# A perceiver block on one core: chunk 2 prepared in the prologue, a maximum of eight heads, and a bias for two chunks

## The chip, the cores and the metric

The kernel runs on one core of a Trainium2 chip. A core has TensorE (PE, matmuls into PSUM), VectorE (DVE), ScalarE (ACT), GpSimd (POOL) and the queue engine SP, which here only issues DMAs. The metric is device time of one execution in microseconds, the median of the runs. All work is float32; the large matmuls take float32r operands, and each number is split into a rounded part (hi) and the rest (lo), so that a product is made of three matmuls (hi x hi, lo x hi, hi x lo).

## The reference

128 tokens `x` of width 256 attend to 12544 context rows with 16 heads of 16; then a gated recurrent mixer and a feed-forward part made of butterfly stages follow. Only the first line concerns the change:

```
x = x + xattn(layernorm(x), ctx, ctx, Wq, bq, Wk, bk, Wv, bv, Wo, bo)   # softmax(q k^T / 4) v, 16 heads
x = x + mixer(layernorm(x), ...)
x = x + ffn(layernorm(x), ...)
```

The softmax is computed with one shift for all heads, queries and keys: exp(s - top/4), where `top` is a maximum of raw scores from the beginning of the context. The sums are compared with a limit (1e20) and a least value (1e-10) at the end; were they outside, a slow path with exact maxima would be run instead.

## The kernel before

The context is cut into 49 chunks of 256 keys. For a chunk, SP loads `raw`, ACT rounds it to `c_hi`, DVE makes `c_lo` (L888). PE projects K into `k_ps` (`project_k`, L438, 12 matmuls of 128x256) and V into `v_ps` (`project_v`, L455, 12). ACT rounds `k_hi` (L716), DVE makes `k_lo` (L894), and three DMAs spread these into `k_stack`, where every head has rows of its own: two for `k_hi`, one for `k_lo`. For chunk 0 ACT issues the two copies of `k_hi`, for all others SP does (`stack_k`). `q_stack` is filled once by six DMAs. `score` (L469) makes four groups of scores for a chunk, four matmuls each: i = 0, 1 are the first 128 keys, heads 0 to 7 and 8 to 15; i = 2, 3 the other 128 keys. They alternate between two PSUM tiles, `scores0` and `scores1`, and ACT's exponential (L733; L734 with a bias) frees a tile again. `weigh` (L484, 64 matmuls a chunk) adds probs x V into `acc`.

Each engine runs a list of its own, in the order of the code, and waits on semaphores. `over_chunks` writes the same `step` for every engine: chunk 0 in line, chunks 1 to 44 in a loop of two per pass, the last four in line. `step(k)` of PE is: scores 0 and 1 of chunk k, K of chunk k+2, scores 2 and 3, V of chunk k+2, weighing of chunk k. ACT ends its step with `c_hi` of chunk k+4, SP loads chunk k+4 in it and stacks chunk k+2. `raw`, `c_hi`, `c_lo`, `k_hi`, `k_lo`, `k_stack` have two buffers each, by the parity of the chunk.

What comes ahead of that is the prologue. PE is kept busy by `warm_up`, then makes Q, K(0), K(1), V(0), the scores 0 and 1 of chunk 0, and V(1). DVE reduces these two score tiles (all 16 heads, L975) to `top` and `top_row` (L977); PE turns `top_row` (L574), DVE reduces it to one number (L979), PE spreads this over all partitions (L577), DVE makes of it `shift` (L983, the bias) and `neg_max` (L984, rows for `q_stack`). Chunk 0 is exponentiated with the bias. For the chunks after it the shift is inside the scores: a row of ones in `k_stack` meets the `neg_max` rows in `q_stack`, which SP loads (`load_shift`, L258) after chunk 0's last scores, and for which PE waits at the end of `step(0)`. Only behind the shift does DVE make `c_lo` of chunk 2, which K(2) in `step(0)` needs.

GpSimd computes the butterflies of the feed-forward weights beside all this; it begins after chunk 1's stack has landed.

Of the kernel before, what the change touches and what calls it, by code (L numbers as in the profile page):

```python
# [25 lines left out]
P = 128  # L26
# [6 lines left out]
TK = 128  # L33
# [23 lines left out]
def perceiver_block(nc: bass.Bass, A):  # L57
    with ExitStack() as ctx:
        def sb(name, shape, dt=F32):
            return ctx.enter_context(nc.sbuf_tensor(name, shape, dt))  # L60
# [31 lines left out]
        c_hi = [sb(f"c_hi{i}", [P, DC, CK], F32R) for i in range(2)]  # L92
        c_lo = [sb(f"c_lo{i}", [P, DC, CK], F32R) for i in range(2)]
# [7 lines left out]
        top = sb("top", [P, 2])  # L101
# [166 lines left out]
        class Chunk:  # L268
# [47 lines left out]
        def _(sp):  # L316
# [33 lines left out]
            for t in range(CT):  # L350
                sp.dma_start(bv2[:, t, :], row_on_all("bv")).then_inc(wv_in, 16)
            sp.wait_ge(stacks_set, 1)
# [5 lines left out]
            load_context(peeled(2))  # L358
            sp.wait_ge(stacks_set, 2)
            stack_k(peeled(1))  # L360
            load_context(peeled(3))
            for i in range(2):
                sp.dma_start(up_y[i][:, :], A["w_exp"][i]).then_inc(up_in, 16)
            load_context(peeled(4))
            sp.wait_ge(rows_ready, 1)
            sp.wait_ge(scored, 4)
            load_shift(shift_in)
# [62 lines left out]
        def _(pe):  # L430
            def times_wk(par):

                terms = ((wk_hi, c_hi), (wk_lo, c_hi), (wk_hi, c_lo))
                for g in range(2):
                    n = 0
                    for w, c in terms:
                        for kc in range(DC):
                            last = pe.matmul(k_ps[par][:, g, :], w[:, kc, g * P:(g + 1) * P],  # L438
                                             c[par][:, kc, :], start=(n == 0), stop=(n == 5))
                            n += 1  # L440
                return last

            def project_k(k):
                pe.wait_ge(split, k.c + 1)
                wait_from(pe, k_lo_done, k.c - 1, k, 2)
                times_wk(k.par).then_inc(k_done, 1)

            def times_wv(par):

                terms = ((c_hi, wv_hi), (c_hi, wv_lo), (c_lo, wv_hi))  # L450
                for t in range(CT):
                    n = 0
                    for c, w in terms:
                        for kc in range(DC):
                            last = pe.matmul(v_ps[:, t, :], c[par][:, kc, t * TK:(t + 1) * TK],  # L455
                                             w[:, kc, :], start=(n == 0), stop=(n == 5))
                            n += 1
                return last

            def project_v(k):  # L460
                pe.wait_ge(split, k.c + 1)
                wait_from(pe, v_ready, k.c, k, 1)
                times_wv(k.par).then_inc(v_done, 1)
# [103 lines left out]
            project_v(peeled(0))  # L567
            pe.wait_ge(q_stacked, 16 * (STACK - 1) * Q_PARTS)
# [39 lines left out]
            def general():  # L608
                pe.wait_ge(g_shift_in, 32)
                with pe.Fori(0, NCH) as n:  # L610
                    pe.wait_ge(g_split, n + 1)
                    times_wk(0).then_inc(g_k, 1)
# [9 lines left out]
                with pe.Fori(0, NCH) as n:  # L622
                    pe.wait_ge(g_split, n + (NCH + 1))
                    times_wk(0).then_inc(g_k, 1)
# [87 lines left out]
        def _(act):  # L712
# [11 lines left out]
            def high_context(k):  # L724
                act.wait_ge(raw_in[k.par], 16 * k.nth)
                wait_from(act, k_done, k.c - 1, k, 2)
                wait_from(act, v_done, k.c - 1, k, 2)
                act.activation(c_hi[k.par][:, :, :], raw[k.par][:, :, :], ACT.Copy).then_inc(split_hi, 1)  # L728
# [30 lines left out]
            copy_k(act, k_hi, 2, 0, stacked[0])  # L759
            act.preload_act_table_set("exp_and_others")  # L760
            k_high(peeled(1))
            high_context(peeled(2))
            act.wait_ge(shift_ready, 1)

            def step(k):
                for i in range(4):
# [3 lines left out]
                    exp_scores(i, shift[:, 0:1] if k.number == 0 else None).then_inc(exped, 1)  # L770
                    if i == 0 and k.number == 0:
                        high_context(k.later(3))
                    if i == 1 and k.has(2):
                        k_high(k.later(2))
# [96 lines left out]
        def _(dve):  # L871
# [15 lines left out]
            def low_context(par):  # L887
                return dve.tensor_tensor(c_lo[par][:, :, :], raw[par][:, :, :], c_hi[par][:, :, :],  # L888
                                         ALU.subtract)
# [53 lines left out]
            def lower_context(k):  # L943
# [3 lines left out]
                low_context(k.par).then_inc(split, 1)  # L947
# [37 lines left out]
            lower_context(peeled(2))  # L985
# [51 lines left out]
            def general():  # L1037

                def split_next(nth):
# [3 lines left out]
                    low_context(0).then_inc(g_split, 1)  # L1043
# [284 lines left out]
```

## Time and profile before

| | us |
|---|---|
| median of 3 runs (395.99 to 397.75) | 396.18 |
| the profiled execution | 394.62 |
| its span, first to last instruction | 392.8 |
| PE busy in the span | 378.9 |
| DVE, ACT, POOL busy | 203.1, 273.6, 334.0 |

Busy time is summed over the span. PE's share of 96% is an average: the loop has another limit than the two ends. A wait is read from the idle time ahead of an instruction and from what released it, written as [idle <- releaser]. The chain of waits goes back from the last instruction, at each step to what released it.

### The profile page before, as it was taken

The numbers are of one execution on the slowest core, as the hardware profiler recorded it, in microseconds if no ns is written. First come the engines' busy times: TensorE is split into PE (matmuls) and PEld (weight loads), VectorE is DVE, ScalarE is ACT, GpSimd is POOL, SyncE is SP. The second block draws the span as 40 slices with busy tenths as digits, with TensorE's granted clock in tenths as the row PEclk, the third lists the DMA queues.
The fourth block names the chain that finished last, engine by engine and source line by source line (L and its number), as shares of the span: only waits on it lengthen the run. The fifth ranks groups of instructions, "written<-read, shape, count | busy, mean of one in ns | idle before, by whom it ended". The sixth has DMA issues, their size and how long they took to land.

```text
span 392.8 us, 13560 instructions
## 1 busy us (share of the span) xinstructions
PE 378.9 (96%) x5368; PEld 353.7 (90%) x5368; DVE 203.1 (52%) x300; ACT 273.6 (70%) x391; POOL 334.0 (85%) x243
## 2 busy tenths in 40 slices
PE   7689999999999999999999999999999999988987
PEld 5589999999999999999999999999999999866966
DVE  6643456335754473566455345554574454136873
ACT  4378686867778686867778686868778686754651
POOL 5259999999999999999999999999999999997000
DMA  6884766757747657674765739656665664892000
GB/s 180 302 306 163 272 215 242 289 166 264 267 160 251 208 190 187 231 282 161 264 201 199 281 117 303 220 205 176 227 248 195 232 228 147 260 398 101 0 3 13
DMA packets 36192, 82.06 MB, mean 209 GB/s; under 512 B 5393, under 2 KB 6817, under 8 KB 33105
## 3 DMA queue, kind: packets, MB, share of 16 engines
q1 hardware_dynamic: 32464, 59.10, 42.4%
q0 software_dynamic: 3424, 22.24, 17.0%
q10 hardware_dynamic: 288, 0.52, 0.4%
q8 instruction: 9, 0.15, 0.1%
q14 instruction: 7, 0.05, 0.0%
HBM read 42.78 MB, written 0.13 MB: 109 GB/s over the span
## 4 chain that ended last, share of the span: by engine, by line
PE 90%; DVE 6%; issue 1%; DMA 1%; ACT 1%; SPq 1%; DVEq 0%; ACTq 0%
PE scores L469 26%; PE acc L484 23%; PE k_ps L438 17%; PE v_ps L455 17%; PE acc L536 1%; DMA k_stack<-k_lo 1%; PE k_ps L706 1%; PE scores L669 1%; PE scores L699 1%; SPq L247 1%; DVE probs L1085 1%; DVE top L975 1%; ACT probs L733 1%; PE scores L508 1%; DVE xn_T L940 0%
## 5 line engine op out<-in xcount | busy, mean ns | idle before, releaser
L733 ACT ACTIVATE probs<-scores 128x1024 f32<-128x1024 f32 x192 | 186.2, 1027 | 76.6 <-PE scores L469 76.4
L469 PE MATMUL scores<-q_stack,k_stack 128*128 128x256 f32 x784 | 115.8, 290 | 3.1 <-ACT probs L733 1.6
L469 PEld LDWEIGHTS scores<-q_stack,k_stack 128*128 128x128 f32 x784 | 100.4, 188 | 13.7 <-issue 11.2
L1242 POOL TENSOR_TENSOR prod<-down_y,stage_w 128x1024 f32<-128x1024 f32 x40 | 97.0, 2450 | 1.0
L1242 POOL TENSOR_TENSOR prod<-up_y,stage_w 128x1024 f32<-128x1024 f32 x40 | 97.0, 2450 | 0.9
L484 PE MATMUL acc<-probs,v_sb 128*32 128x128 f32 x3136 | 95.8, 274 | 0.0
L888 DVE TENSOR_TENSOR c_lo<-raw,c_hi 128x512 fp32r<-128x512 f32 x49 | 93.2, 1902 | 0.6 <-ACT c_hi L728 0.4
L484 PEld LDWEIGHTS acc<-probs,v_sb 128*32 128x32 f32 x3136 | 82.6, 110 | 6.3
L906 DVE TENSOR_TENSOR v_sb<-v_ps,bv 128x512 f32<-128x512 f32 x49 | 33.8, 690 | 100.1 <-PE acc L484 100.0
L894 DVE SCALAR_TENSOR_TENSOR k_lo<-k_ps,bk,k_hi 128x256 fp32r<-128x256 f32 x98 | 42.8, 478 | 59.6 <-ACT k_hi L716 59.4
L1247 POOL TENSOR_TENSOR up_y<-prod 128x512 f32<-128x512 f32 x40 | 55.0, 1396 | 1.6
L1247 POOL TENSOR_TENSOR down_y<-prod 128x512 f32<-128x512 f32 x40 | 53.6, 1360 | 1.6
L716 ACT ACTIVATE k_hi<-k_ps,bk 128x256 fp32r<-128x256 f32 x98 | 41.1, 471 | 0.3 <-PE k_ps L438 0.3
L438 PE MATMUL k_ps<-c_hi,wk_hi 128*128 128x256 f32 x196 | 39.1, 281 | 1.8 <-DVE c_lo L888 1.8
L455 PE MATMUL v_ps<-wv_hi,c_hi 128*128 128x256 f32 x196 | 38.8, 280 | 0.7 <-DVE wv_lo L882 0.7
L438 PE MATMUL k_ps<-c_hi,wk_lo 128*128 128x256 f32 x196 | 39.0, 280 | 0.0
L438 PE MATMUL k_ps<-c_lo,wk_hi 128*128 128x256 f32 x196 | 38.7, 278 | 0.0
L455 PE MATMUL v_ps<-wv_lo,c_hi 128*128 128x256 f32 x196 | 38.6, 278 | 0.0
L455 PE MATMUL v_ps<-wv_hi,c_lo 128*128 128x256 f32 x196 | 38.4, 277 | 0.0
L728 ACT ACTIVATE c_hi<-raw 128x512 fp32r<-128x512 f32 x49 | 31.6, 644 | 8.9 <-DMA raw<-ctx_dram 8.7
L438 PEld LDWEIGHTS k_ps<-c_hi,wk_hi 128*128 128x128 f32 x196 | 29.9, 188 | 2.1 <-DVE c_lo L888 2.1
L455 PEld LDWEIGHTS v_ps<-wv_hi,c_hi 128*128 128x128 f32 x196 | 29.9, 188 | 0.9 <-DVE wv_lo L882 0.9
(161 smaller groups left out, 304.3 us busy)
## 6 DMA issues: line engine op xcount, KB each, us to landing
k_stack<-k_hi SPq DMA_DIRECT2D x96, 256.0 KB, 2.5
raw<-ctx_dram SPq DMA_DIRECT2D x49, 256.0 KB, 2.8
k_stack<-k_lo SPq DMA_DIRECT2D x49, 256.0 KB, 2.5
stage_w<-up_w_dram POOLq DMA_DIRECT2D x10, 1024.0 KB, 6.5
stage_w<-down_w_dram POOLq DMA_DIRECT2D x10, 1024.0 KB, 5.5
up_y<-w_exp_dram SPq DMA_DIRECT2D x2, 512.0 KB, 4.9
down_y<-w_con_dram POOLq DMA_DIRECT2D x2, 512.0 KB, 6.8
in_w<-in_w_dram SPq DMA_DIRECT2D x1, 1024.0 KB, 6.6
```

The lines of the kernel that those rows point to most:

```text
L438: last = pe.matmul(k_ps[par][:, g, :], w[:, kc, g * P:(g + 1) * P], c[par][:, kc, :], start=(n == 0), stop=(n == 5))
L455: last = pe.matmul(v_ps[:, t, :], c[par][:, kc, t * TK:(t + 1) * TK], w[:, kc, :], start=(n == 0), stop=(n == 5))
L469: last = pe.matmul(scores[i % 2][:, j * 2 * NQ:(j + 1) * 2 * NQ], k_stack[par][:, j, g, t * TK:(t + 1) * TK], q_stack[:, :, j, g, :], star ...
L484: last = pe.matmul(acc[32 * (h % 4):32 * (h % 4) + VW, 2 * g + h // 4, :], v_sb[par][:, t, 8 * g + h, :], probs[i][:, h, :], start=(begin ...
L716: last = act.activation(k_hi[par][:, g, :], k_ps[par][:, g, :], ACT.Identity, bias=bk[:, g:g + 1])
L728: act.activation(c_hi[k.par][:, :, :], raw[k.par][:, :, :], ACT.Copy).then_inc(split_hi, 1)
L733: return act.activation(to, ps, ACT.Exp, scale=DH ** -0.5)
L888: return dve.tensor_tensor(c_lo[par][:, :, :], raw[par][:, :, :], c_hi[par][:, :, :], ALU.subtract)
L894: last = dve.scalar_tensor_tensor(out=k_lo[par][:, g, :], in0=k_ps[par][:, g, :], scalar=bk[:, g:g + 1], in1=k_hi[par][:, g, :], op0=ALU.a ...
L906: return dve.tensor_tensor(v_sb[par][:, :, :, 0:DH].rearrange("p t h d -> p (t h) d"), v_ps[:, :, :].rearrange("p t (h d) -> p (t h) d", d ...
L1242: last = pool.tensor_tensor(prod[a][:, :], y[:, :], stage_w[n % 2][:, a, :], ALU.mult)
L1247: last = pool.tensor_tensor(y_v[:, :, a, :], p_v[:, :, 0, :], p_v[:, :, 1, :], ALU.add)
```

## The change

Five things are changed together.

1. `c_hi` and `c_lo` get a third buffer, used by chunk 2 alone (`part`), and `peeled(2)`'s context is loaded by SP ahead of the `q_stack` copies, rounded by ACT behind chunk 0's stack copies, and `c_lo` made by DVE behind `wv_lo`.
2. PE makes K(2) between V(0) and the first scores, and V(2) in `step(0)` between scores 2 and 3; ACT rounds `k_hi` of chunk 2 in the prologue.
3. The maximum is taken of `scores0` alone, that is heads 0 to 7 over the first 128 keys.
4. The bias is used for chunks 0 and 1. `load_shift` moves to SP's `step(1)`, behind chunk 1's last scores (`scored` 8 in place of 4); PE waits for it at the end of chunk 1.
5. `over_chunks` writes chunks 0, 1 and 2 in line and has one pass less.

```diff
-        c_hi = [sb(f"c_hi{i}", [P, DC, CK], F32R) for i in range(2)]
-        c_lo = [sb(f"c_lo{i}", [P, DC, CK], F32R) for i in range(2)]
+        c_hi = [sb(f"c_hi{i}", [P, DC, CK], F32R) for i in range(3)]
+        c_lo = [sb(f"c_lo{i}", [P, DC, CK], F32R) for i in range(3)]
...
+                self.part = 2 if number == 2 else par
...
-            step(peeled(0))
-            with eng.Fori(0, (NCH - 5) // 2) as n:
-                step(Chunk(2 * n + 1, 1, n + 1))
-                step(Chunk(2 * n + 2, 0, n + 2))
+            for c in range(3):
+                step(peeled(c))
+            with eng.Fori(0, (NCH - 7) // 2) as n:
+                step(Chunk(2 * n + 3, 1, n + 2))
+                step(Chunk(2 * n + 4, 0, n + 3))
...
+                if k.number == 1:
+                    sp.wait_ge(rows_ready, 1)
+                    sp.wait_ge(scored, 8)
+                    load_shift(shift_in)
                 if k.has(2):
                     stack_k(k.later(2))
...
-                if k.has(2):
+                if k.has(2) and k.number != 0:
                     project_k(k.later(2))
                 for i in (2, 3):
                     pe.wait_ge(exped, 4 * k.c + i - 1)
                     score(k, i)
-                if k.has(2):
+                    if k.number == 0 and i == 2:
+                        project_v(k.later(2))
+                if k.has(2) and k.number != 0:
                     project_v(k.later(2))
...
-                if k.number == 0:
+                if k.number == 1:
                     pe.wait_ge(shift_in, 16 * Q_PARTS)
...
+            lower_context(peeled(2))
+            v_out(peeled(0))
             k_low(peeled(1))
-            v_out(peeled(0))
-            for i in range(2):
-                dve.wait_ge(scored, i + 1)
-                last = dve.tensor_reduce(top[:, i:i + 1], scores[i][:, :], AX_X, ALU.max)
-            chain(last)
-            dve.tensor_reduce(top_row[:, :], top[:, :], AX_X, ALU.max).then_inc(max_read, 1)
+            dve.wait_ge(scored, 1)
+            dve.tensor_reduce(top_row[:, :], scores[0][:, :], AX_X, ALU.max).then_inc(max_read, 1)
...
-            lower_context(peeled(2))
```

PE from the end of V(0) on, before (the number behind a tile's name is its buffer):

```order
L455 MATMUL v_ps<-wv_hi,c_lo0 128x256 x2
L469 MATMUL scores0<-q_stack,k_stack0 128x256 [waits stacked0,q_lo_stacked,q_stacked]
L469 MATMUL scores0<-q_stack,k_stack0 128x256 x3
L469 MATMUL scores1<-q_stack,k_stack0 128x256 x4
L455 MATMUL v_ps<-wv_hi,c_hi1 128x256 [waits v_ready,split]
...
L574 MATMUL acc<-ident,top_row 1x128 [waits max_read]
L577 MATMUL acc<-top_all,one_row 128x1 [waits pool_const,top_ready]
L438 MATMUL k_ps0<-c_hi0,wk_hi 128x256 [waits k_lo_done,split]
...
L469 MATMUL scores0<-q_stack,k_stack0 128x256 [waits exped]
```

The same place after the change:

```order
L457 MATMUL v_ps<-wv_hi,c_lo0 128x256 x2
L440 MATMUL k_ps0<-c_hi2,wk_hi 128x256 [waits k_lo_done,split]
...
L471 MATMUL scores0<-q_stack,k_stack0 128x256 [waits stacked0,q_lo_stacked,q_stacked]
...
L471 MATMUL scores1<-q_stack,k_stack0 128x256 x4
L457 MATMUL v_ps<-wv_hi,c_hi1 128x256 [waits v_ready,split]
...
L577 MATMUL acc<-ident,top_row 1x128 [waits max_read]
L580 MATMUL acc<-top_all,one_row 128x1 [waits pool_const,top_ready]
L471 MATMUL scores0<-q_stack,k_stack0 128x256 [waits exped]
...
L457 MATMUL v_ps<-wv_hi,c_hi2 128x256 [waits v_ready,split]
...
L471 MATMUL scores1<-q_stack,k_stack0 128x256 [waits exped]
```

K(2), read from the third buffer, has moved from behind the two small matmuls of the maximum to ahead of the first scores, and V(2) stands between the two last score groups of chunk 0.

SP's queue from the first loads to chunk 2's stack, before:

```order
L351 DMA bv2<-bv_dram 128x256 x2
L247 DMA q_stack<-q_hi 16x4x256 [waits q_hi_ready,stacks_set]
L247 DMA q_stack<-q_hi 16x4x256 x3
L241 DMA k_stack0<-k_lo0 32x4x512 [waits k_lo_done,first_set]
L319 DMA raw0<-ctx_dram 128x512 [waits split]
...
L319 DMA raw1<-ctx_dram 128x512 [waits split]
...
L319 DMA raw0<-ctx_dram 128x512 [waits split]
L258 DMA q_stack<-neg_max 1x8x128 [waits scored,rows_ready]
...
L241 DMA k_stack0<-k_hi0 32x4x512 [waits scored,k_hi_done]
```

and after:

```order
L352 DMA bv2<-bv_dram 128x256 x2
L320 DMA raw0<-ctx_dram 128x512 [waits split]
L246 DMA q_stack<-q_hi 16x4x256 [waits q_hi_ready,stacks_set]
L246 DMA q_stack<-q_hi 16x4x256 x3
L240 DMA k_stack0<-k_lo0 32x4x512 [waits k_lo_done,first_set]
L320 DMA raw1<-ctx_dram 128x512 [waits split]
...
L240 DMA k_stack0<-k_lo0 32x4x512 [waits k_lo_done]
L320 DMA raw1<-ctx_dram 128x512 [waits split]
L257 DMA q_stack<-neg_max 1x8x128 [waits scored,rows_ready]
L257 DMA q_stack<-neg_max 1x8x128
L240 DMA k_stack1<-k_hi1 32x4x512 [waits scored,k_hi_done]
```

Each context load has moved up by one place, chunk 2's ahead of the `q_stack` copies; the `neg_max` rows stand behind chunk 2's stack and chunk 5's load, ahead of chunk 3's stack.

## Rows read from the trace of the kernel before

**Rows 1.** Stretch: length, busy us (instructions) of PE, PEld, DVE, ACT, POOL, clock, DMA.

```profile
20.84:339.90 319.06, 319.06 (x4886) 303.69 (x4887) 160.77 (x188) 238.04 (x328) 305.18 (x193) 1.00 0.64 223
```

**Rows 2.** Chain of waits in the prologue: start us, us on the chain, what.

```profile
11.20 3.99 DMA k_stack<-k_lo
...
16.07 2.37 DVE top L975 x2
...
20.22 0.58 DVE c_lo L888
...
20.84 1.68 PE k_ps L438 x12
```

**Rows 3.** Timeline of PE: start us, us, engine, line, operation, [idle before <- releaser].

```profile
13.44 0.40 PE L455 MATMUL v_ps<-wv_hi,c_lo 128*128 128x256 f32 x2
...
15.32 1.18 PE L469 MATMUL scores<-q_stack,k_stack 128*128 128x256 f32 x8 [1.49 <-DMA k_stack<-k_lo]
...
17.49 0.39 PE L455 MATMUL v_ps<-wv_hi,c_lo 128*128 128x256 f32 x2
...
18.67 0.27 PE L574 MATMUL acc<-ident,top_row 128*1 128x128 f32 x1 [0.79 <-DVE top_row L977]
...
22.36 1.18 PE L469 MATMUL scores<-q_stack,k_stack 128*128 128x256 f32 x8
...
24.84 1.96 PE L484 MATMUL acc<-probs,v_sb 128*32 128x128 f32 x64
...
26.73 1.21 PE L469 MATMUL scores<-q_stack,k_stack 128*128 128x256 f32 x8
```

**Rows 4.** Timeline of DVE and ACT in the prologue.

```profile
11.41 0.69 DVE L882 TENSOR_TENSOR wv_lo<-wv_acc,wv_hi 128x512 fp32r<-128x512 f32 x1
11.45 1.28 ACT L760 ACT_TABLE_LOAD   x1 [1.38 <-issue]
...
20.10 1.11 ACT L734 ACTIVATE probs<-scores,shift 128x1024 f32<-128x1024 f32 x1 [3.58 <-DVE shift L983]
```

**Rows 5.** Timeline of SP's queue: the issues of DMAs.

```profile
4.98 0.91 SPq L351 DMA_DIRECT2D bv<-bv_dram  x2
8.53 2.57 SPq L247 DMA_DIRECT2D q_stack<-q_hi  x4
...
11.93 1.26 SPq L319 DMA_DIRECT2D raw<-ctx_dram  x1
...
23.62 1.54 SPq L258 DMA_DIRECT2D q_stack<-neg_max  x2
```

**Rows 6.** Tiles raw (0 to 30 us) and k_stack (0 to 20): ns least/median/most, landing.

```profile
L728 ACT ACTIVATE c_hi<-raw x5: 622/632/635, 5.0 to 27.0; 128x512 fp32r<-128x512 f32 x5
L888 DVE TENSOR_TENSOR c_lo<-raw,c_hi x5: 673/683/696, 6.4 to 27.7; 128x512 fp32r<-128x512 f32 x5
...
DMA to landing us min/median/max: 2.6/3.6/6.2
...
DMA to landing us min/median/max: 3.0/3.3/4.0
```

**Rows 7.** A stretch of the prologue, columns as in rows 1: DMA share last but one.

```profile
9.00:11.00 2.00, 1.32 (x12) 1.19 (x11) 1.59 (x5) 0.84 (x2) 1.17 (x2) 1.00 0.25 76
```

**Rows 8.** Chain of waits: K of chunks 3, 5, 47, 48.

```profile
27.94 1.41 PE k_ps L438 x12
...
41.54 1.41 PE k_ps L438 x12
...
326.81 1.41 PE k_ps L438 x12
...
333.58 1.41 PE k_ps L438 x12
```

**Rows 9.** End of the butterflies on POOL (timeline) and their reading by PE (chain).

```profile
352.43 2.04 POOL L1247 TENSOR_TENSOR down_y<-prod 128x512 f32<-128x512 f32 x2
...
379.08 0.44 PE k_ps L645 x4
```

More of the change, by code:

```diff
@@ L100, in perceiver_block @@
         neg_max = sb("neg_max", [H, NQ], F32R)
-        top = sb("top", [P, 2])
         top_row = sb("top_row", [P, 1])
@@ L351, in _ @@
                 sp.dma_start(bv2[:, t, :], row_on_all("bv")).then_inc(wv_in, 16)
+            load_context(peeled(2))
             sp.wait_ge(stacks_set, 1)
@@ L357, in _ @@
             stack_k(peeled(0))
-            load_context(peeled(2))
+            load_context(peeled(3))
             sp.wait_ge(stacks_set, 2)
             stack_k(peeled(1))
-            load_context(peeled(3))
+            load_context(peeled(4))
             for i in range(2):
                 sp.dma_start(up_y[i][:, :], A["w_exp"][i]).then_inc(up_in, 16)
[L364 to L367, printed above, removed]
             def load_late():
@@ L430, in _, with times_wk @@
         def _(pe):
-            def times_wk(par):
+            def times_wk(par, part):
                 terms = ((wk_hi, c_hi), (wk_lo, c_hi), (wk_hi, c_lo))
@@ L438, in times_wk @@
                             last = pe.matmul(k_ps[par][:, g, :], w[:, kc, g * P:(g + 1) * P],
-                                             c[par][:, kc, :], start=(n == 0), stop=(n == 5))
+                                             c[part][:, kc, :], start=(n == 0), stop=(n == 5))
                             n += 1
@@ L445, in project_k, with times_wv @@
                 wait_from(pe, k_lo_done, k.c - 1, k, 2)
-                times_wk(k.par).then_inc(k_done, 1)
-            def times_wv(par):
+                times_wk(k.par, k.part).then_inc(k_done, 1)
+            def times_wv(part):
                 terms = ((c_hi, wv_hi), (c_hi, wv_lo), (c_lo, wv_hi))
@@ L454, in times_wv @@
                         for kc in range(DC):
-                            last = pe.matmul(v_ps[:, t, :], c[par][:, kc, t * TK:(t + 1) * TK],
+                            last = pe.matmul(v_ps[:, t, :], c[part][:, kc, t * TK:(t + 1) * TK],
                                              w[:, kc, :], start=(n == 0), stop=(n == 5))
@@ L462, in project_v @@
                 wait_from(pe, v_ready, k.c, k, 1)
-                times_wv(k.par).then_inc(v_done, 1)
+                times_wv(k.part).then_inc(v_done, 1)
             def times_q(par, i):
@@ L567, in _ @@
             project_v(peeled(0))
+            project_k(peeled(2))
             pe.wait_ge(q_stacked, 16 * (STACK - 1) * Q_PARTS)
@@ L611, in general @@
                     pe.wait_ge(g_split, n + 1)
-                    times_wk(0).then_inc(g_k, 1)
+                    times_wk(0, 0).then_inc(g_k, 1)
                     pe.wait_ge(g_k_copied, 16 * STACK * n + 16 * STACK)
@@ L623, in general @@
                     pe.wait_ge(g_split, n + (NCH + 1))
-                    times_wk(0).then_inc(g_k, 1)
+                    times_wk(0, 0).then_inc(g_k, 1)
                     times_wv(0).then_inc(g_v, 1)
@@ L725, in high_context @@
                 act.wait_ge(raw_in[k.par], 16 * k.nth)
-                wait_from(act, k_done, k.c - 1, k, 2)
-                wait_from(act, v_done, k.c - 1, k, 2)
-                act.activation(c_hi[k.par][:, :, :], raw[k.par][:, :, :], ACT.Copy).then_inc(split_hi, 1)
+                wait_from(act, k_done, k.c - 1, k, 3)
+                wait_from(act, v_done, k.c - 1, k, 3)
+                act.activation(c_hi[k.part][:, :, :], raw[k.par][:, :, :], ACT.Copy).then_inc(split_hi, 1)
             def exp_scores(i, shift_at=None):
@@ L759, in _ @@
             copy_k(act, k_hi, 2, 0, stacked[0])
+            high_context(peeled(2))
             act.preload_act_table_set("exp_and_others")
             k_high(peeled(1))
-            high_context(peeled(2))
+            k_high(peeled(2))
+            high_context(peeled(3))
             act.wait_ge(shift_ready, 1)
@@ L769, in step @@
                         act.wait_ge(weighed, 4 * k.c + i - 3)
[L770 to L773, printed above, removed]
+                    exp_scores(i, shift[:, 0:1] if k.number in (0, 1) else None).then_inc(exped, 1)
+                    if i == 1 and k.has(2) and k.number != 0:
                         k_high(k.later(2))
@@ L885, in high_context, with low_context @@
                 return dve.tensor_copy(c_hi[par][:, :, :], raw[par][:, :, :])
-            def low_context(par):
-                return dve.tensor_tensor(c_lo[par][:, :, :], raw[par][:, :, :], c_hi[par][:, :, :],
+            def low_context(par, part):
+                return dve.tensor_tensor(c_lo[part][:, :, :], raw[par][:, :, :], c_hi[part][:, :, :],
                                          ALU.subtract)
@@ L946, in lower_context @@
                 dve.wait_ge(split_hi, k.c + 1)
-                low_context(k.par).then_inc(split, 1)
+                low_context(k.par, k.part).then_inc(split, 1)
             for js in (slice(0, 1), slice(1, GP)):
@@ L1042, in split_next @@
                     dve.wait_ge(g_hi, nth)
-                    low_context(0).then_inc(g_split, 1)
+                    low_context(0, 0).then_inc(g_split, 1)
                 chain(dve.memset(mx[:, :], LOWEST), g_step)
```

## The prediction

> **What bounds the kernel now.** I read the windows first. From 20.84 us to 339.90 us TensorE (PE) is busy for all of 319.06 us at a granted clock of 1.00 [rows 1]; the loop over chunks is bound by PE alone, no wait of PE stands in it, and a change that only moves other engines' work there is worth nothing. So the prologue decides: whatever lets PE begin its unbroken work earlier, or takes work out of that stretch into an earlier hole, comes off the end one for one.
>
> The chain of waits names the holes [rows 2]. Chunk 0's k_lo copy is issued at 11.20 and lands 3.99 us later; the scores wait for it until 15.32, and PE stands idle 1.49 us [rows 3]. Then VectorE (DVE) reduces two score tiles, 2.37 us; then two tiny matmuls turn and spread the maximum; then c_lo of chunk 2 (20.22, 0.58 us of it on the chain), which stands behind all of that in DVE's order; then K of chunk 2 at 20.84 [rows 2]. From there PE never stops. I call the groups S(c,i) (four score matmuls of chunk c, part i), K(c), V(c) (12 projections each) and W(c) (64 weighing matmuls).
>
> **The change, part by part.**
>
> *Chunk 2's context early.* SP's queue ends its first loads at 5.89 (4.98 + 0.91) and next issues at 8.53, on q_hi [rows 5]. The new load waits for chunk 0's c_lo, done at about 7.1 (6.4 + 0.68 [rows 6]), so it is issued in SP's empty 2.6 us. Its issue takes 0.4 to 1.26 us (the row at 11.93 is the slowest form of this very load [rows 5]); with 1.26 it ends by 8.4, still before 8.53, so I cost it at nothing; the cover would be gone if the issue were over 1.4 us. Context loads take 2.6, 3.6 or 6.2 us to land (least, median, most [rows 6]): by 9.8 to 10.8, 13.4 at worst. DMA engines are busy only 0.25 of 9 to 11 us [rows 7], so I take the median. In the old place, at 11.93, now stands chunk 3's load of the same size, so what surrounds the k_lo copy is the same and S(0,0) is not freed earlier by it.
>
> *Its split.* ScalarE (ACT) rounds c_hi of chunk 2 right after its two DMA issues, at 11.45, ahead of the table load [rows 4]: 0.63 us [rows 6], which pushes the table load and k_hi of chunk 1 back by as much. DVE takes c_lo (0.68 us [rows 6]) after wv_lo, from 12.10 to 12.8 [rows 4]. Queued behind it are v_sb(0) and k_lo(1); v_sb(0) begins when V(0) ends (13.84 [rows 3]), so k_lo(1) is done at about 15.5, 1 us later than without, and with the slowest landing of a stack copy, 4.0 [rows 6], chunk 1's stack is there at 19.5. It is read first at S(1,0), after 24; over 4 us cover that. GpSimd waits for this stack too, to begin its butterflies; they end at 354.47 (352.43 + 2.04), and PE reads them after 379 [rows 9], so a late start of 1 us there costs nothing.
>
> *K(2) ahead of S(0,0).* V(0) issues its last pair at 13.44 [rows 3]; pairs of a projection are 0.235 us apart (1.41 us for 12 [rows 8]), so K(2) starts at 13.67 and hands PE over at 15.08. c_lo(2) is ready at 12.8, so the new wait in front of S(0,0) ends 0.87 us before PE gets there. S(0,0) still waits for the copy until 15.32: K(2) fits the 1.49 us hole, and the hole shrinks to 0.24. ACT rounds k_hi(2) after 15.2, where it was idle.
>
> *Eight heads.* One reduce of 1.18 us instead of 2.37 [rows 2] plus a joining one: DVE is ready at 16.07 + 1.18 = 17.25 instead of about 18.62. But the transpose stands behind V(1) on PE, whose last pair is issued at 17.49 [rows 3], so it runs at 17.49 + 0.235 = 17.72, not 17.30. Against 18.67 that is 0.95 us, not 1.37. From the transpose to the first exponential it was 18.67 to 20.10 [rows 3, 4], 1.43 us, and stays: 19.15. ACT's c_hi(3) now waits for V(1) (about 17.9), takes 0.63 and is done at 18.6, before that.
>
> *What is late next.* S(0,2) needs scores tile 0 back: 19.15 + 1.11 (exponential [rows 4]) + 0.04 to 0.05 (gap from c_lo's end to K(2) at 20.84 [rows 2]) = 20.30. Before, S(0,2) ran at 22.36 and W(0) at 24.84 [rows 3]: 2.48 us for eight score matmuls and V(2). The same work stands there now, only with V(2) between S(0,2) and S(0,3). A start from standstill costs 0.11 us (K(2) took 20.84 to 22.36, 1.52, against 1.41 in the flow [rows 2, 3, 8]). So W(0) starts at 20.30 + 2.48 + 0.11 = 22.89, and **1.95 us** are gained. Checked the other way: K(2) off the path -1.52, shift earlier -0.95, the wait for the first exponential where K(2) covered it +0.41 (1.15 against 0.74 from the exponential to PE's start), start-up +0.11.
>
> *Small terms.* The last quarter of W(0) needs exponential (0,3): scores are released 0.75 us after their start (15.32 to 16.07 [rows 2, 3]), plus 1.11 and 0.05 makes 1.91 us after S(0,3); PE comes to it after 0.53 (four of those eight score matmuls, half of 2.48 - 1.41) and three quarters of W's 1.89 (24.84 to 26.73 [rows 3]), 1.95. In chunk 1, whose exponentials now have the bias, S(1,3) needs the second at 0.75 + 2 x 1.11 + 0.05 = 3.02 after S(1,0), and PE is there after twelve score matmuls (1.60) and K (1.41), 3.01. Both just fit: 0 to 0.1 us lost. The loop loses one pass and two chunks stand in line: a pass of two chunks takes 13.60 (27.94 to 41.54), two chunks in line 2 x 6.77 (326.81 to 333.58) = 13.54 [rows 8], so -0.06. These cancel; I take 0.
>
> *The shift rows* are now loaded after S(1,3) and awaited before S(2,0). On SP they are queued behind chunk 5's context load (its wait is long over) and ahead of chunk 3's stack, 1.54 us of issue [rows 5], as they stood ahead of chunk 2's before. The sequence between release and need is the same, V and W. Before: issued at 23.62, second half at about 24.4, S(1,0) at 26.73 without a loss (24.84 + 1.89 [rows 3]), so they landed within 2.3 us. I cost it at nothing, cover 0 to 0.3 us.
>
> **Sum.** The profiled execution took 394.62 us, of which 392.8 are its span; 394.62 - 1.95 = 392.7. The runs have a median of 396.18, 1.56 above that execution, and I carry the difference over: 396.18 - 1.95 = **394.2 us**. A measurement of this kernel tells apart about 0.5%, 1.98 us: the forecast lies on that bound.
>
> **Rivals.** *A: the early load is late or in the way.* K(2)'s wait stands ahead of S(0,0). If the load takes 6.2 us [rows 6], it lands at 13.35, c_lo(2) is done at 14.75 (0.63 + 0.68 and two gaps), K(2) ends at 16.2 and S(0,0) is 0.9 late, k_lo(1) about as late ahead of the maximum: gain 1.0, 395.2 us. It bites from a landing at 12.3 on. Against it speaks the share of 0.25 at 9 to 11 us. The Trainium skill ("DMA: Bandwidth & Descriptors", Queues, rings and completion order) says that descriptors of one ring are consumed in order and that each DMA engine serves the rings in turn; by that the q_stack copies, now behind the load on SP's ring, would come later by the load's transfer and the sum would be this rival's. Whether the load still runs when they are issued no row here shows; the quarter share says that little is left to queue behind.
>
> *B: the shift rows come late, the side of slower.* Chunk 2's first scores then take the place of the old wait. A landing of 2.3 us after the second issue is free; beyond it PE stands still one for one. It turns the gain into a loss at 2.3 + 1.95 = 4.25 us, and with the slowest landing of this stretch, 6.2 [rows 6], it loses 3.9: 396.18 + 1.95 = 398.1 us. For it: the margin is nearly nothing, and GpSimd's weight loads share the DMA engines. Against it: these are two copies of a few KB, and at 24 us they were in time.
>
> *C: S(0,0) moves too.* The k_lo copy took 3.99 us where stack copies had 3.0, 3.3 and 4.0 [rows 6]; with chunk 1's copies issued 0.6 us later than before it may land sooner. K(2) then holds S(0,0) to 15.08, 0.24 more: gain 2.2, 394.0 us.
>
> *D: the change does not do what it says*, the maximum of eight heads is too small and the slow path runs. That path sweeps twice more over all 49 chunks, hundreds of us; the limit on a row's sum is 1e20, so a score over the eight heads' maximum by some 46 after scaling would be needed. Below 1 in 100, outside the range.
>
> **How the numbers follow.** Forecast 0.66 (0.3 over the bound of 1.98, 0.36 under), C 0.15 (0.13 over, 0.02 under), A 0.14 (within), B 0.05 (0.01 within, 0.04 slower). Faster by over 0.5%: 0.43; within 0.5%: 0.53; slower: 0.04. Range: down to C (394.0) and as much further as k_lo's landing scatters (4.0 - 3.3 = 0.7 [rows 6]) and the runs of before go below their median (0.2), 393.1; up to A (395.2) with the small terms' 0.1 and B's first tenths, 395.6.
>
> **What would show it.** K(2) in the profile after between 13.7 and 15.1 and at most 0.3 us of idle before S(0,0); the transpose at 17.7, waiting for PE and not for DVE; the first exponential at 19.15; S(0,2) at 20.3 as the last idle of PE, with the exponential as releaser; W(0) at 22.9; no idle before S(2,0). It would be wrong if S(0,0) waits for c_lo(2) (A), if PE stands before S(2,0) (B), or if gaps open in chunks 1 and 2.

## The result, and the profile after

| us | before | after |
|---|---|---|
| median, measured side by side (6 executions each) | 396.78 | 394.09 |
| lowest to highest | 395.99 to 397.75 | 392.98 to 395.24 |
| profiled execution | 394.62 | 393.35 |
| its span | 392.8 | 391.6 |

The ratio is 0.9939, with an interval of 0.9914 to 0.9963: the change makes the kernel faster by 0.4 to 0.9%. A second build of the same code (e1 below) gave 0.995 [0.9929, 0.9971].

Timeline of PE after, the rows that answer to [rows 3] and to the chain's K in [rows 2] (start us, us, engine, line, operation, [idle before <- releaser]):

```profile
13.54 0.40 PE L440 MATMUL k_ps<-c_hi,wk_hi 128*128 128x256 f32 x2
...
15.12 1.19 PE L471 MATMUL scores<-q_stack,k_stack 128*128 128x256 f32 x8
...
17.30 0.39 PE L457 MATMUL v_ps<-wv_hi,c_lo 128*128 128x256 f32 x2
17.53 0.27 PE L577 MATMUL acc<-ident,top_row 128*1 128x128 f32 x1
...
20.13 0.74 PE L471 MATMUL scores<-q_stack,k_stack 128*128 128x256 f32 x4 [1.59 <-ACT probs L739]
...
22.64 1.95 PE L486 MATMUL acc<-probs,v_sb 128*32 128x128 f32 x64
```

K(2) begins at 13.54, its 12 matmuls take 1.41 us in the flow, to 14.95, and S(0,0) follows at 15.12: of the hole of 1.49 us some 0.17 are left, for which the profile names no releaser. The transpose stands directly behind V(1)'s last pair (17.30 + 0.23 = 17.53) and names no releaser: PE is late here, not DVE. S(0,2) is the last idle of PE, released by the first exponential. W(0) starts at 22.64 instead of 24.84.

Timeline of the other engines after, in answer to [rows 4] and [rows 5]:

```profile
6.99 0.33 SPq L320 DMA_DIRECT2D raw<-ctx_dram  x1
8.39 2.58 SPq L246 DMA_DIRECT2D q_stack<-q_hi  x4
...
11.07 0.69 SPq L240 DMA_DIRECT2D k_stack<-k_lo  x1
...
11.34 0.63 ACT L733 ACTIVATE c_hi<-raw 128x512 fp32r<-128x512 f32 x1 [1.41 <-DMA raw<-ctx_dram]
...
12.07 0.69 DVE L893 TENSOR_TENSOR c_lo<-raw,c_hi 128x512 fp32r<-128x512 f32 x1
...
15.87 1.23 DVE L980 TENSOR_REDUCE top_row<-scores 128x1 f32<-128x1024 f32 x1 [0.58 <-PE scores L471]
...
18.97 3.13 ACT L739 ACTIVATE probs<-scores,shift 128x1024 f32<-128x1024 f32 x3 [0.53 <-DVE shift L986]
...
28.29 2.04 SPq L257 DMA_DIRECT2D q_stack<-neg_max  x2
```

The early load is issued in 0.33 us. ACT waits for it, but c_lo(2) is done at 12.76 and PE asks for it at 13.54. `top_row` is done at 17.10, 0.43 us before the transpose runs. The windows, in answer to [rows 7] and [rows 1]:

```profile
20.13:338.23 318.10, 318.08 (x4874) 302.29 (x4875) 156.81 (x187) 236.43 (x324) 303.85 (x193) 1.00 0.64 223
9.00:11.00 2.00, 1.33 (x11) 1.33 (x12) 1.59 (x5) 0.84 (x2) 1.16 (x2) 1.00 0.53 193
```

PE's unbroken work now starts at 20.13; the early load doubles the DMA engines' share at 9 to 11 us, from 0.25 to 0.53. Not all of the 2.20 us of W(0) reach the end. The timeline of PE in the tail, after (first fence) and before (second), shows the output projection, the ten idle matmuls with which the code behind the branch keeps PE busy (the branch asks whether the slow path is needed), and the transpose of the normalised tokens:

```profile
351.58 1.13 PE L531 MATMUL v_ps<-wo,attn_T 128*128 128x256 f32 x4 [0.17 <-DVE attn_T L1016]
354.03 2.58 PE L510 MATMUL acc<-k_stack,wk_hi 128*128 128x512 f32 x10 [1.33 <-issue]
356.46 0.38 PE L549 MATMUL scores<-ident,xn_tok 128*128 128x128 f32 x2
```

```profile
353.26 1.13 PE L529 MATMUL v_ps<-wo,attn_T 128*128 128x256 f32 x4 [0.18 <-DVE attn_T L1014]
355.01 2.57 PE L508 MATMUL acc<-k_stack,wk_hi 128*128 128x512 f32 x10 [0.62 <-issue]
357.67 0.44 PE L547 MATMUL scores<-ident,xn_tok 128*128 128x128 f32 x2
```

The lead is 2.20 us at W(0), 1.68 at the projection (353.26 - 351.58) and 1.21 at the transpose (357.67 - 356.46), which is the span's difference. So 0.52 were lost over the loop and 0.47 behind the branch: there PE waits 1.33 us with no releaser instead of 0.62, the idle matmuls start later, and the transpose queues behind them.

### The profile page after: what moved, and what is told of

Same layout as the page of the kernel before. It is cut to its first block, busy times and chain, and to the rows that moved or that the text cites. A ratio compares the mean times of both kernels' runs of the same rounds, so it can differ in the third digit from the quotient of the medians.

```text
span 391.6 us, 13517 instructions
## 1 busy us (share of the span) xinstructions
PE 378.6 (97%) x5368; PEld 353.4 (90%) x5368; DVE 199.1 (51%) x298; ACT 274.0 (70%) x391; POOL 333.6 (85%) x243
## 4 chain that ended last, share of the span: by engine, by line
PE 91%; DVE 6%; issue 2%; ACT 1%; DVEq 0%; ACTq 0%
PE scores L471 26%; PE acc L486 24%; PE v_ps L457 17%; PE k_ps L440 17%; PE acc L510 1%; PE k_ps L711 1%; PE scores L674 1%; PE scores L704 1%; DVE probs L1087 1%; ACT probs L738 1%; PE scores L510 1%; DVE k_stack L955 0%; DVE xn_T L945 0%; PE scores L659 0%; PE scores L562 0%
## 5 line engine op out<-in xcount | busy, mean ns | idle before, releaser
L738 ACT ACTIVATE probs<-scores 128x1024 f32<-128x1024 f32 x188 | 182.3, 1027 | 75.6 <-PE scores L471 75.6
L893 DVE TENSOR_TENSOR c_lo<-raw,c_hi 128x512 fp32r<-128x512 f32 x49 | 90.3, 1842 | 0.5 <-ACT c_hi L733 0.4
L1249 POOL TENSOR_TENSOR up_y<-prod 128x512 f32<-128x512 f32 x40 | 53.8, 1366 | 1.6
```

The costliest lines, as they stand in the source:

```text
L738: return act.activation(to, ps, ACT.Exp, scale=DH ** -0.5)
L893: return dve.tensor_tensor(c_lo[part][:, :, :], raw[par][:, :, :], c_hi[part][:, :, :], ALU.subtract)
L1249: last = pool.tensor_tensor(y_v[:, :, a, :], p_v[:, :, 0, :], p_v[:, :, 1, :], ALU.add)
```

## Experiments

Each ratio is to the kernel before, measured beside it (medians 396.09 to 396.16). Where it helps, the executions are told apart by their mean granted clock, which each of them lists: some have 1.00, others 0.996 or 0.995.

**e0 and e1: the two kernels again,** unchanged.

> The kernel before, unchanged, to see where its rows and its times lie on the same chip as the others. Theory (the prologue decides): W(0) starts at 24.8 us, the span is 392.8, and where two executions differ by more than 0.5 us the difference is in the loop or the tail, not in the prologue. Rival (part of the measured 2.69 us is not the prologue): the median of the runs lies 1.5 us above the profiled execution, and the mean granted clock of the long ones is below 1.000.

> The changed kernel, unchanged. Theory: W(0) starts 2.0 to 2.2 us earlier than in the kernel before, and the time is lower by 2.0 us, ratio 0.995, give or take 0.3 us from the tail. Rival (only half of the prologue's gain arrives): the time is lower by 1.3 us, as the two profiled executions have it (393.35 against 394.62), ratio 0.9968, with PE waiting about 1.3 us for instructions after the branch where the kernel before waits 0.6.

e0: 1.0006 [0.9981, 1.0031], as it must be. Its profiled execution took 396.46 us at a clock of 1.00, 1.84 more than the one that the prediction rests on, though W(0) stands at 24.85 as there. The timelines of ACT and PE and the landing of the context loads (least, median, most, 0 to 30 us) show why:

```profile
28.94 0.63 ACT L728 ACTIVATE c_hi<-raw 128x512 fp32r<-128x512 f32 x1 [3.50 <-DMA raw<-ctx_dram]
30.54 0.73 PE L469 MATMUL scores<-q_stack,k_stack 128*128 128x256 f32 x4 [1.19 <-ACT probs L733]
31.45 0.74 PE L469 MATMUL scores<-q_stack,k_stack 128*128 128x256 f32 x4 [0.18 <-ACT probs L733]
...
DMA to landing us min/median/max: 3.1/3.9/8.1
```

A context load of 8.1 us (6.2 at most in [rows 6]) holds `c_hi` of chunk 4 on ACT, chunk 1's exponentials queue behind it, and PE stands 1.37 us. From W(0) to W(1) it takes 8.68 us instead of 6.82, which is the whole difference. The kernel before can lose this. After the change each context load is issued one place earlier, and within the first 30 us the slowest of them landed after 3.9 to 4.5 us in the profiles of after, e1, e3, e4, e6, e7, e9, e11 and e12 (5.7 in e8), after 4.1 to 8.1 in those of before, e0, e2 and e5. Deeper in the loop every profile has loads of 7 to 9 us, and there the wait can return: in e12 PE stood 0.77 us for a late stack copy while ACT waited 2.79 us for a context load, and from W(8) to W(9) it took 7.86 us instead of 6.78.

e1: 0.995 [0.9929, 0.9971], median 394.51. Its profiled execution, 395.15 us, has S(0,2) at 20.73 with the same idle time ahead of it as after, and then lower rows. Timeline of PE, and a window (columns as in [rows 1]):

```profile
20.73 0.91 PE L471 MATMUL scores<-q_stack,k_stack 128*128 128x256 f32 x4 [1.58 <-ACT probs L739]
21.44 0.63 PE L457 MATMUL v_ps<-wv_hi,c_hi 128*128 128x256 f32 x2
...
24.82 1.95 PE L486 MATMUL acc<-probs,v_sb 128*32 128x128 f32 x64
...
34.03 1.22 PE L471 MATMUL scores<-q_stack,k_stack 128*128 128x256 f32 x8 [0.34 <-DMA q_stack<-neg_max]
```

```profile
22.00:23.00 1.00, 1.00 (x7) 1.00 (x6) 0.00 (x0) 0.80 (x1) 0.00 (x0) 0.50 1.16 328
```

The granted clock is 0.50, the 1.2 GHz level, from about 21.2 to 24.6 us: the pairs of V(2) come 0.43 us apart instead of 0.235, and from S(0,2) to W(0) it takes 4.09 us instead of 2.51. That is 1.6 us, and it has the size of the split between executions: of after and e1 together, 6 have a clock of 0.999 or 1.00 (392.68 to 393.96 us, median 393.2) and 12 one of 0.995 or 0.996 (median 394.7). Before has a split too: of the 35 executions of before beside e1, 22 show the lower mean (median 396.19) and 13 have 1.00 (394.75 to 396.80, median 395.73). Where in an execution its clock fell is seen only in the profiled ones; the rest show the mean.

**e2: the maximum of eight heads alone,** in the kernel before.

```diff
-            for i in range(2):
-                dve.wait_ge(scored, i + 1)
-                last = dve.tensor_reduce(top[:, i:i + 1], scores[i][:, :], AX_X, ALU.max)
-            chain(last)
-            dve.tensor_reduce(top_row[:, :], top[:, :], AX_X, ALU.max).then_inc(max_read, 1)
+            dve.wait_ge(scored, 1)
+            dve.tensor_reduce(top_row[:, :], scores[0][:, :], AX_X, ALU.max).then_inc(max_read, 1)
```

> The kernel before with one part of the change: the maximum is taken of heads 0 to 7 only. Theory: the transpose is held by V(1) on PE and comes 0.95 us earlier, not 1.37; c_lo(2) and K(2) behind it come 0.95 earlier and so does the end: ratio 0.9976. Rival (DVE alone decides): 1.37 us, ratio 0.9965.

0.9977 [0.9958, 0.9997], median 395.37. W(0) came at 23.98, 0.86 earlier. But the `neg_max` rows were then late (timeline of PE):

```profile
17.75 0.27 PE L574 MATMUL acc<-ident,top_row 128*1 128x128 f32 x1
...
27.06 1.21 PE L469 MATMUL scores<-q_stack,k_stack 128*128 128x256 f32 x8 [1.13 <-DMA q_stack<-neg_max]
```

The transpose waits for V(1) here too: the shorter maximum gains 0.92 (18.67 - 17.75), close to the 0.95 of the prediction. Rival B's mechanism exists; in this kernel it took 1.13 us of one execution, more than the 0.86 gained. So the ratio meets the expected 0.9976 by some luck: 8 of e2's 12 executions have full clock, of before's 13 of 35, and among executions of like clock the difference is 0.5 to 0.6 us (395.70 against 396.19 at the lower mean, 395.11 against 395.73 at 1.00).

**e3: the change with the maximum of sixteen heads:** e2's diff reversed, on the kernel after.

> The changed kernel with the maximum of all 16 heads put back; everything else of the change stays. Theory (two parts that add up): DVE needs a second reduce of 1.2 us and the joining one, the transpose waits for DVE at 18.5 instead of for PE at 17.5, and W(0) starts 0.95 us later than in the changed kernel (22.6 to 23.6): the gain over the kernel before falls to 1.0 us, ratio 0.9975. Rival (K(2) is hidden only because the maximum is short): the gain falls to 0.5 us or less, ratio 0.999.

0.9992 [0.997, 1.0014], median 395.63. Timeline of PE:

```profile
15.45 1.19 PE L472 MATMUL scores<-q_stack,k_stack 128*128 128x256 f32 x8
...
18.80 0.27 PE L578 MATMUL acc<-ident,top_row 128*1 128x128 f32 x1 [0.79 <-DVE top_row L984]
...
21.41 0.76 PE L472 MATMUL scores<-q_stack,k_stack 128*128 128x256 f32 x4 [1.58 <-ACT probs L740]
```

From S(0,0) to S(0,2) it takes 5.96 us, after the change 5.01: 0.95 more, as the theory has it (the other 0.33 by which S(0,2) comes later than after are S(0,0)'s). So in the rows the two parts add up. The ratio is the rival's, though the theory's 0.9975 lies within the interval: 11 of 12 executions have the lower clock, of before beside it 18 of 28, and at the lower clock 0.7 us of the gain are left (395.68 against 396.36).

**e4: the change with the bias for chunk 0 only,** so that `load_shift` stands in SP's `step(0)`.

```diff
-                if k.number == 1:
+                if k.number == 0:
                     sp.wait_ge(rows_ready, 1)
-                    sp.wait_ge(scored, 8)
+                    sp.wait_ge(scored, 4)
                     load_shift(shift_in)
...
-                    exp_scores(i, shift[:, 0:1] if k.number in (0, 1) else None).then_inc(exped, 1)
+                    exp_scores(i, shift[:, 0:1] if k.number == 0 else None).then_inc(exped, 1)
```

> The changed kernel with the bias for chunk 0 alone: the shift rows are loaded after chunk 0's last scores and awaited before S(1,0). V(2) now stands ahead of these last scores, so only W(0) is left between release and need, 1.9 us instead of 3.2. Theory: PE stands 0.8 to 1.5 us before S(1,0), with the copy of neg_max as releaser; ratio to the kernel before 0.998. Rival (the rows land in time anyway, so the second biased chunk brings nothing): no wait there, ratio 0.995 as the changed kernel.

0.9998 [0.9982, 1.0014], median 395.70. W(0) is at 22.95, 1.89 us ahead of before; about half of that goes at the next group:

```profile
25.79 1.22 PE L471 MATMUL scores<-q_stack,k_stack 128*128 128x256 f32 x8 [0.89 <-DMA q_stack<-neg_max]
```

V(2) now lies ahead of S(0,3), so only W(0) is left between the release of the rows and their use. The profiled execution, at full clock, keeps 1.0 us at W(1) (30.64 against 31.66). The median keeps less than can be told from nothing; 10 of 12 executions have the lower clock, and where the rest goes is not shown. Without the fourth part of the change the others together are not shown to pay.

**e5: chunks 1 and 2 in line alone,** in the kernel before (the fifth part of the change).

> The kernel before with one part of the change: chunks 1 and 2 written in line, one pass of the loop fewer, all else as it was. Theory: 0.06 us less, which no run can tell from nothing, ratio 1.000. Rival (the longer code costs something): PE waits 0.7 us longer for instructions after the branch behind the attention and the passes get longer by some hundredths, together 0.5 to 1.0 us more, ratio 1.0013 to 1.0025.

1.0007 [0.9985, 1.0029]: nothing by itself. The loop is as long as before (W(0) to the last W 323.05 us, before 323.06). Its profiled execution has the lower clock, and shows what this costs in the prologue of before. Timeline of PE: the first pair of K(2) behind the maximum, and W(0):

```profile
21.11 0.80 PE L439 MATMUL k_ps<-c_hi,wk_hi 128*128 128x256 f32 x2 [1.16 <-DVE c_lo L889]
...
26.38 1.96 PE L485 MATMUL acc<-probs,v_sb 128*32 128x128 f32 x64
```

From K(2) to W(0) it takes 5.27 us, against 4.00 in before's profile (20.84 to 24.84): 1.27 for the clock.

**e8: context 2 loaded in its old place.**

```diff
-            load_context(peeled(2))
             sp.wait_ge(stacks_set, 1)
...
             stack_k(peeled(0))
-            load_context(peeled(3))
+            load_context(peeled(2))
             sp.wait_ge(stacks_set, 2)
             stack_k(peeled(1))
-            load_context(peeled(4))
+            load_context(peeled(3))
...
+            load_context(peeled(4))
```

> The changed kernel with chunk 2's context load put back behind chunk 0's stack copy on SP, and the loads of chunks 3 and 4 back to their places. K(2) still stands ahead of S(0,0) on PE. Theory: c_hi(2) comes at about 15.9 us, c_lo(2) at 17.2, K(2) ends at 18.7 and S(0,0), which could run at 15.3, waits behind it: 3.4 us later, and the kernel is 1.2 to 1.5 us slower than the kernel before, ratio 1.0035. Rival (the early load is not needed, the copy would do): S(0,0) at 15.3 to 16 and a ratio of 0.995 to 0.997.

1.0084 [1.0063, 1.0104], median 399.13. Timeline of PE:

```profile
17.70 0.80 PE L440 MATMUL k_ps<-c_hi,wk_hi 128*128 128x256 f32 x2 [3.50 <-DVE c_lo L893]
...
20.43 1.35 PE L471 MATMUL scores<-q_stack,k_stack 128*128 128x256 f32 x8
```

The wait of 3.50 us has the expected size and stands where rival A put it, ahead of S(0,0). What was missed: behind this idle the clock falls (0.50 from 18 to 20 us), K(2) takes 2.73 us instead of 1.58, and S(0,0) is 5.3 us late, 0.5 of which is V(0)'s later start in this execution. The time is 3.0 us over the kernel before, twice what was expected.

**e9: V(1) cut in two,** its first half ahead of the transpose, its second behind the spread, and `c_hi(3)` behind the first exponential.

```diff
-            project_v(peeled(1))
+            pe.wait_ge(split, 2)
+            pe.wait_ge(v_ready, 1)
+            times_wv(1, (0,))
             pe.wait_ge(max_read, 1)
...
+            times_wv(1, (1,)).then_inc(v_done, 1)
...
-            high_context(peeled(3))
...
+                    if i == 0 and k.number == 0:
+                        high_context(k.later(3))
```

> The changed kernel with V(1) cut in two: its first six matmuls stay ahead of the transpose, the other six go behind the spreading of the maximum; ACT's c_hi(3), which waits for V(1), goes behind the first exponential. Theory (the transpose is held by V(1) on PE, not by the reduce on DVE): it runs when the reduce ends, 0.35 to 0.45 us earlier relative to S(0,0) (2.0 instead of 2.4 us behind it), W(0) comes 0.4 earlier, ratio to the kernel before 0.994 where the changed kernel had 0.995. Rival (the reduce or something behind it decides): the transpose moves by less than 0.1 us.

0.9947 [0.9929, 0.9966], median 393.74. Timeline of PE:

```profile
15.13 1.19 PE L471 MATMUL scores<-q_stack,k_stack 128*128 128x256 f32 x8 [0.15 <-DMA k_stack<-k_lo]
...
17.16 0.27 PE L579 MATMUL acc<-ident,top_row 128*1 128x128 f32 x1
...
18.11 0.51 PE L457 MATMUL v_ps<-wv_hi,c_hi 128*128 128x256 f32 x2
...
19.77 0.74 PE L471 MATMUL scores<-q_stack,k_stack 128*128 128x256 f32 x4 [0.69 <-ACT probs L742]
```

The transpose comes 2.03 us after S(0,0) instead of 2.41: V(1) did hold it, by 0.38 us. W(0) is at 22.33, 0.31 ahead of after, and the output projection at 350.95, 0.63 ahead, but the transpose behind the branch is only 0.07 ahead. Timeline of DVE and PE in the tail:

```profile
354.21 0.67 DVE L941 SCALAR_TENSOR_TENSOR newton<-rstd,var 128x1 f32<-128x1 f32 x1
...
355.10 0.78 DVE L944 TENSOR_TENSOR rstd<-rstd,newton 128x1 f32<-128x1 f32 x1
...
356.39 0.44 PE L549 MATMUL scores<-ident,xn_tok 128*128 128x128 f32 x2 [0.40 <-DVE xn_tok L945]
```

These two operations of the normalisation took 0.27 and 0.16 us after the change. In e9 GpSimd's last butterflies still ran beside them, to 355.86; in after they ended at 353.78. That they slow DVE is argued from this overlap alone. The span is 391.7, and the time is not told apart from that of after.

**e7: V(2) behind S(0,3),** as in the kernel before.

```diff
-                    if k.number == 0 and i == 2:
-                        project_v(k.later(2))
-                if k.has(2) and k.number != 0:
+                if k.has(2):
                     project_v(k.later(2))
```

> The changed kernel with V(2) put back behind S(0,3), as step 0 had it. Theory: S(0,3) waits for the second exponential, 21.2 against 20.7 us, so PE stands 0.6 us, and the last quarter of W(0) has its exponential in time because V(2) lies between: 0.6 us slower than the changed kernel, ratio to the kernel before 0.9965. Rival (the place of V(2) is indifferent): no wait of PE there, ratio 0.995.

0.9969 [0.9953, 0.9986], median 395.23, 0.7 above e1. The size fits a wait of S(0,3) for the second exponential, but it is not shown: the interval overlaps that of e1, and the row itself is not seen. The profiled execution has the lower clock just there, and from S(0,2) to W(0) it takes 4.09 us, as in e1.

**e11: five idle matmuls between the spread and S(0,2)** of after.

```diff
+            pe.wait_ge(k_lo_done, 2)
+            keep_warm(5, k_ps[1][:, :, :].rearrange("p g n -> p (g n)"))
```

> The changed kernel with five idle matmuls of 128x512, about 1.3 us, between the spreading of the maximum and S(0,2), into a PSUM tile that is free there; they end before the first exponential does. In some profiles (of the changed kernel and of the kernel with chunks in line) the granted clock is 0.5 for about 3 us after the idle 1.6 us at that place, and W(0) comes 1.4 us late. Theory: this idle stretch is what lets the clock fall; filled, no profile shows it, and the longer times (394.4 to 395.2) go away: median 393.0, ratio 0.992. Rival (the fall comes from elsewhere, earlier holes or chance): times spread as before, ratio 0.995.

0.9946 [0.9927, 0.9966], median 393.83. Timeline of PE:

```profile
19.12 1.44 PE L510 MATMUL k_ps<-k_stack,wk_hi 128*128 128x512 f32 x5
20.78 0.74 PE L471 MATMUL scores<-q_stack,k_stack 128*128 128x256 f32 x4 [0.22 <-ACT probs L741]
```

By the ratio alone this decides nothing. By the clock it does: all 12 executions have 0.999 or 1.00, where e4, with 1.58 us of idle in this place and measured beside it, had 10 of 12 lower, and e1 9 of 12. So with that idle stretch filled the clock does not fall. Yet the executions still scatter from 392.6 to 396.18, and their median is 0.7 above those of after and e1 at full clock; where that time goes is open.

**e6: eight idle matmuls behind the branch instead of ten.**

```diff
-WARM = (10, 5, 9)
+WARM = (8, 5, 9)
```

> The changed kernel with 8 in place of 10 idle matmuls behind the branch that follows the attention. In its profile PE waited 1.33 us for instructions there, 0.62 in the kernel before, and the transpose of the normalized tokens came 0.5 us after these were ready, held by the idle matmuls. Theory: with 8 the transpose follows at once (0.06 us) whatever the wait, and the end comes 0.0 to 0.5 us earlier, ratio 0.9945. Rival (the wait itself is on the chain): no change.

0.9951 [0.9929, 0.9974], median 394.06 without one execution of 400.58: no difference to after. Timeline of PE in the tail:

```profile
354.50 2.13 PE L510 MATMUL acc<-k_stack,wk_hi 128*128 128x512 f32 x8 [1.47 <-issue]
356.47 0.38 PE L549 MATMUL scores<-ident,xn_tok 128*128 128x128 f32 x2
```

From the projection (351.90 here) to this transpose it is 4.57 us, against 4.88 after and 4.41 before: 0.3 of the 0.47 us come back in this execution, though the wait behind the branch was even longer. In a median whose executions are 1.5 us apart this can't be seen.

**e12: e9, e6 and three idle matmuls behind V(1)'s second half.**

> All three together: V(1) cut in two, three idle matmuls of 0.26 us between its second half and S(0,2), 8 idle matmuls behind the branch. Theory: the gains of 0.4 and up to 0.5 us add to the changed kernel's, W(0) at 22.2 to 22.6 us when S(0,0) runs at 15.1 to 15.4, median 393.2, ratio 0.993. Rival (these gains are below what scatters from execution to execution): ratio 0.995.

0.9933 [0.9915, 0.995], median 393.73, the lowest ratio of all; 5 of 6 executions at full clock. W(0) is at 22.61, and 1.08 us (7.86 - 6.78, under e0) were lost later, in the loop. Its interval overlaps that of after: no version is shown to beat it.

## Why the prediction was right, and where it was not

*The prologue* went as worked out. K(2) filled the hole; its wait for `c_lo(2)` cost nothing. S(0,0) came at 15.12, not 15.32. That has the size of rival C (0.2 of its 0.24 us), but 0.13 of it is the k_lo copy's earlier issue (11.07 against 11.20) and not a quicker landing; in e9 a wait of 0.15 was left, in e7 and e12 one of 0.19. From S(0,0) to the transpose I had 2.40 and the profile 2.41, from there to the exponential 1.43 and 1.44, from the exponential to S(0,2) 1.15 and 1.16, from S(0,2) to W(0) 2.59 and 2.51. The gain at W(0) is 2.20 instead of 1.95, the difference being S(0,0) and the last 0.08. It is the gain of one execution: S(0,0) lies between 15.12 and 15.77 in the nine profiles with this prologue and the early load, largely as V(0) begins at 11.97 to 12.64, while from S(0,0) to S(0,2) it takes 5.00 to 5.02 us in every one that keeps V(1) and the maximum as in after and leaves S(0,2) to the exponential. e2 and e9 show that V(1), not DVE, holds the transpose, which is where 1.37 became 0.95.

*The small terms* are where the sum failed: "These cancel; I take 0" was off by 1.0 us in the profiled pair. First, the loop. From W(0) to the last W it took 323.59 us (22.64 to 346.23), before 323.06. The first two intervals between Ws are 6.88 and 6.82 (before 6.82 and 6.78), with the 0.08 of the shift rows in them. One later interval is 6.97 instead of 6.78, with ACT waiting 1.93 us for a context load in it; e6 and e7 have one such interval too (6.98, 7.00, ACT waiting 1.90 and 1.92). The rest are steps of 0.04, whose cause was not followed. Chunks 1 and 2 in line are not the reason, as e5's loop shows. Second, the tail, which the prediction did not look at: the wait of PE behind the branch was 0.62 to 0.64 in the profiles of before, e0 and e2, and 0.78 to 1.47 in those of all eleven kernels with three chunks in line, e5 among them (0.80). Where the wait was 0.78 to 0.91 it cost nothing: from the projection to the transpose it took 4.36 to 4.45 us in e3, e4, e5 and e7, 4.37 to 4.42 in before, e0 and e2. With 1.06 (e1, e11) it took 4.60, with after's 1.33 it took 4.88, so a loss of 0.47 us belongs to that execution. That the longer code is the reason is argued from this grouping alone. The Trainium skill ("Runtime: NRT & Kernel Launch", Instruction fetch mechanics) says that a taken branch whose target is outside the window of loaded code waits for a fetch; a wait at this branch, which all fourteen profiles have, agrees with that, but no run here shows the fetch itself or why it is longer with the longer code.

*The shift rows.* "I cost it at nothing, cover 0 to 0.3" was right in order and, by 0.04 us in one profile, short in size: the waits ahead of S(2,0) were 0.08 in after, 0.34 in e1 and 0.16 in e6. That is rival B at less than a fifth of the 1.95 us that turn the sign; e3, e7, e9, e11 and e12 have no such wait. That this term would have been 0.9 us had the rows stayed in `step(0)`, as e4 shows, stood nowhere in the prediction.

*The carried difference.* I moved 1.56 us, from the profiled execution to the median, over to the new kernel without knowing what it was. e0, e1 and e5 name two parts: the clock's fall, 1.3 to 1.6 us, in most executions, and a late context load, 1.86 us in e0's profile. The first stays, because the change moves the idle time (1.16 us ahead of K(2) before, 1.59 ahead of S(0,2) after) and doesn't remove it. The second is not in the profiles after at that place; how many executions of before have it is not known. Among executions with the lower clock the change gains 1.54 us (396.19 - 394.65, e1 and the kernel before beside it), among those at full clock about 2.5 (395.73 - 393.2, where only 6 of after and e1 count). The measured gain was 2.69 us beside the first runs and 1.64 in e1 (396.15 - 394.51); the forecast's 1.95 lies between. So that the median landed within 0.1 us of the forecast is in part luck: the lead in the prologue was larger, 1.0 us was given back in the profiled pair, and the difference carried over was made of parts that I hadn't known.

*Rivals.* A didn't happen: the q_stack copies landed in 2.5 us in the median (2.0 to 3.4), before in 2.2 (1.9 to 3.4), and S(0,0) was earlier, not later. Of the rule cited for it (the Trainium skill, "DMA: Bandwidth & Descriptors", Queues, rings and completion order) at most these 0.3 us show here. The quarter share of DMA at 9 to 11 us that spoke against A was read without the load: with it the share is 0.53. e8 shows that the mechanism bites when the load is really late. B bit by tenths, C came in size, less so in its mechanism. D, which would have cost hundreds of microseconds, did not happen.

## What to carry to other kernels

A known hole of the engine that sets the end can be filled with later work, if that work's inputs get buffers of their own and its loads are issued early enough; the price of a late one (e8) is larger than the gain. When a reduction is shortened, look at what stands ahead of its reader in that engine's order, since the gain ends there. And when work is pulled forward, what used to lie between a small transfer and its use is pulled away with it (e2, e4): move the transfer's use as well, here by a second chunk with the bias.

Before a difference between the profiled execution and the median is carried over, its cause should be known: here the mean granted clock of each execution would have told one part of it at once.

## What the runs showed that I had not expected

- After 1.16 to 1.59 us of idle PE in the prologue the granted clock fell to 0.50 for about 3 us, as the profiles of e1, e3, e5 and e7 show. By their mean clock this happened in many executions, not in all: 12 of 18 of after and e1, 22 of 35 of before. With 0.22 us of idle in that place the mean was lower in none of 12 (e11), with 0.69 in 2 of 7 (e9), with none in 1 of 6 (e12). The length of that one stretch does not settle it: e2 has the 1.16 us of before, without the 0.79 ahead of the transpose, and the lower mean in 4 of 12. A fall cost 1.27 us (e5) to 1.6 (e1).
- The same context load, 256 KB, landed after 2.6 to 8.1 us within the first 30 us of the same kernel.
- The wait of PE behind the slow path's branch, with no releaser in the profile, was from 0.62 to 1.47 us.
